# Attention scores from 32-row strips, with queries and keys laid out by role through a DRAM image

## Chip, cores and metric

The kernel runs on one core of a Trainium2 chip. The metric is the device time in microseconds (us) of one execution. Times of single instructions come from one profiled execution.

## What is computed

The layer takes x of 32 batches, 256 rows and 128 channels. First comes attention on the layer-normed x with 16 heads of 8 channels, a causal mask and a linear bias per head, then a mixture of 8 experts of which each row takes two. All inputs and outputs are float32.

```python
Q = (x @ W_Q.T).reshape(b, s, H, HD).transpose(0, 2, 1, 3)      # K, V likewise; H = 16, HD = 8
attn = jnp.einsum('bhqd,bhkd->bhqk', Q, K) / jnp.sqrt(jnp.float32(HD))
bias = slopes[:, None, None] * rel[None, :, :]                   # rel = min(k - q, 0)
attn = jnp.where(causal[None, None], attn + bias[None], -jnp.inf)
attn = jax.nn.softmax(attn, axis=-1)
out = jnp.einsum('bhqk,bhkd->bhqd', attn, V)
...
x = x + attention(layernorm(x))
x = x + experts(layernorm(x))      # rms norm, router, top 2 of 8, silu(a) * b @ W2
```

## The kernel before

The program is written by hand: each engine (SP for DMA issues, GpSimd as POOL, ScalarE as ACT, VectorE as DVE, TensorE as PE) has its own list of instructions and its own waits on semaphores, and takes them in that order. There are two stages, attention with routing, then the experts. The change lies in the first.

The first stage is a software pipeline over batches. In iteration i each engine calls `iteration(i, h, even)` for h = 0 and h = 1. A half (i, h) handles four groups of heads out of eight, named p or h, in several batches at once: the scores for the maximum of batch i + 1 go into the two banks of `s1`, the scores for the exponential of batch i into the two banks of `s2`, and projections, values, output and routing of other batches lie between them. A score of one half comes in three pieces u = 0, 1, 2, each of which fills both banks (b = 0, 1): u = 0 is the block of four heads with 128 columns each, u = 1 and 2 are two heads with 256 columns each. VectorE reduces each bank of `s1` to negated maxima (`maxima`, L562); TensorE transposes them (L907), ScalarE copies them to `maxT` (L456), and SP places them by DMA (L328) into rows of the queries, so that the second score comes out with the maximum subtracted. ScalarE then takes the exponential of each bank of `s2` (L472, L490) into `pk0` and `pk1`, and `weigh_values` (L845, L848) multiplies them with the values on 32-column strips of TensorE.

Four heads share a matmul. `project` makes 128 rows that hold four heads of 32 rows each: 4 rows of constants (L798, position and slopes) and three copies of the head's 8 channels, from a widened weight (L799). ScalarE rounds them to fp32r (`hi`, L460 and L484), VectorE adds the low parts in one of the copies (`stack`, L539) and copies each head of the keys into its own 32 rows of the otherwise zero `km` (`masked_keys`, L547); GpSimd does the same for the queries in `qm` (L372). A score is then one matmul of 128 rows and 512 columns (L811, L815, L828, L832), and behind it a mask is added by a bf16 matmul with the identity (L812, L817, L829, L835). `wait(pe, max_ready, ...)` and `wait(pe, exp_ready, ...)` hold the next piece of a bank until it has been reduced or exponentiated.

Of the kernel before, what the change touches and what calls it, by code (L numbers as in the profile page):

```python
# [15 lines left out]
def build_program(nc, x_in, wq_in, wk_in, wv_in, wo_in, const_f32, const_bf16, ln_w_in, wg_in, bg_in, w1a_in, b1_in,  # L16
                  w1b_in, w2_in, b2_in, route_f32, route_bf16, empty_in, result_rows_in, out):
    fp32 = mybir.dt.float32
    fp32r = mybir.dt.float32r
# [33 lines left out]
    with ctx:  # L53
# [8 lines left out]
        cf = sb("cf", [P, 3 + P], fp32)  # L62
        minus_half, lo_rows_q, lo_rows_k = cf[:, 0:1], cf[:, 1:2], cf[:, 2:3]
        ident = cf[:, 3:3 + P]
        mv_all = sb("mv_all", [P, TILES, 2], fp32)
        xs_dram = nc.dram_tensor("expert_inputs", [(E * REGION + EMPTY_TILES) * CHUNK, ROW], fp32, kind="Internal").ap()
        ys_dram = nc.dram_tensor("expert_outputs", [2 * TILES * P + (EMPTY_TILES + E) * CHUNK, D], fp32, kind="Internal").ap()
        w1 = sb("w1", [P, E, 2, F], fp32)
# [22 lines left out]
        with ExitStack() as part_a:  # L91
# [3 lines left out]
            wq = sba("wq", [P, NC, P], fp32)  # L95
            wk = sba("wk", [P, NC, P], fp32)
            wv = sba("wv", [P, D], fp32)
            wo = sba("wo", [P, D], fp32)
            cb = sba("cb", [P, P + 8 * P + S + 2 * NC * P], bf16)
# [3 lines left out]
            pos_rows = cb[:, 9 * P:9 * P + S]  # L103
            const_q = cb[:, 9 * P + S:9 * P + S + NC * P].rearrange("p (c m) -> p c m", c=NC)
            const_k = cb[:, 9 * P + S + NC * P:].rearrange("p (c m) -> p c m", c=NC)
# [7 lines left out]
            hi = sba("hi", [P, 2, 2, S], fp32r)  # L113
            qs = sba("qs", [P, NC, S], fp32r)
            ks = sba("ks", [P, 2, NC, S], fp32r)

            qm = [sba(f"qm{i}", [P, NC, NG, S], fp32r) for i in range(2)]
            km = sba("km", [P, NC, NG, S], fp32r)
            va = sba("va", [P, 2, NT, H, 32], fp32)
            negmax = sba("negmax", [P, NT, 2, NG], fp32)  # L120
            parts = sba("parts", [P, NT, NG, 2, 2], fp32r)
            maxT = sba("maxT", [4 * NG, 2, S], fp32r)
            pk0 = sba("pk0", [P, 2, NG, S], fp32)
            pk1 = sba("pk1", [P, 2, 2, NG, P], fp32)
# [67 lines left out]
            x_loaded = sem("x_loaded")  # L192
            rest_loaded = sem("rest_loaded")
# [10 lines left out]
            km_ready = sem("km_ready")  # L204
            qm_ready = sem("qm_ready")
            v_ps = sem("v_ps")
            v_ready = sem("v_ready")
            hi_k = sem("hi_k")
            hi_q = sem("hi_q")
            proj_k = sem("proj_k")  # L210
            proj_q = sem("proj_q")
            stack_k = sem("stack_k")
            stack_q = sem("stack_q")
# [20 lines left out]
            FIRST, LAST = -2, NB + 4  # L234
# [3 lines left out]
            def schedule(eng, iteration):  # L238

                def step(i):
                    for h in range(2):
                        iteration(i, h, even=i % 2 == 0)
                for i in range(FIRST, STEADY):
                    step(i)
                with eng.Fori(STEADY, NB - 4, 2) as i:
                    for h in range(2):
                        iteration(i, h, even=True)
                    for h in range(2):  # L250
                        iteration(i + 1, h, even=False)
                for i in range(NB - 4, LAST):
                    step(i)
# [12 lines left out]
            last_rows = (as_rows(pk0[:, :, :, :].rearrange("p c g s -> p (c g s)")),  # L266
# [16 lines left out]
            def pair_of(i, h):  # L283

                return i + 1 + h, 1 - h, 2 * i + 3 + h

# [3 lines left out]
            def _(sp):  # L290
# [4 lines left out]
                load_x(0, 2, x_loaded)  # L295

                sp.dma_start(cf[:, :], const_f32).then_inc(w_loaded, 16)
                sp.dma_start(cb[:, :], const_bf16).then_inc(w_loaded, 16)
                sp.dma_start(wq[:, :, :], wq_in).then_inc(w_loaded, 16)
                sp.dma_start(wk[:, :, :], wk_in).then_inc(w_loaded, 16)  # L300
                sp.dma_start(wv[:, :], wv_in).then_inc(w_loaded, 16)
                sp.dma_start(wo[:, :], wo_in).then_inc(w_loaded, 16)

# [6 lines left out]
                load_x(2, NB - 2, rest_loaded)  # L310

                for ab, src in enumerate((w1a_in, w1b_in)):
                    sp.dma_start(w1[:, :, ab, :], src.rearrange("e p f -> p e f")).then_inc(experts_loaded, 16)
                sp.dma_start(b1[:, :, :], b1_in).then_inc(experts_loaded, 16)

                sp.dma_start(xs_dram[E * REGION * CHUNK:, :], empty_in[E * CHUNK:, :]).then_inc(empty_filled, 16)

                def iteration(i, h, even):

                    n, p = i + h, 1 - h  # L320
                    if within(n):
                        g = 2 * i + 1 + h
                        buf = (0 if even else 1) if h == 0 else (1 if even else 0)
                        sp.wait_ge(qm_ready, g + 1)
                        sp.wait_ge(maxT_ready, g + 1)
                        for head in range(NG):
                            row = 32 * head + 28
                            sp.dma_start(qm[buf][row:row + 2, 2 * p:2 * p + 2, head, :].bitcast(fp32),  # L328
                                         maxT[4 * head:4 * head + 4, p, :].bitcast(fp32)
                                         ).then_inc(max_placed[p], 16)  # L330
                schedule(sp, iteration)


# [8 lines left out]
            def _(pool):  # L342
                def zero(buf):
                    return nc.gpsimd.memset(buf.bitcast(fp32), 0.0)

# [8 lines left out]

                def masked_queries(i, h, even):

                    g = 2 * i + 2 + h
                    buf = 1 if even else 0
                    pool.wait_ge(stack_q, g + 1)

                    wait(pool, s2_ps, 6 * (g - 3))

                    pool.wait_ge(rstd_ready, cap(i + 3, NB))
                    if picks_at(i, even):
                        if h == 0:
                            pool.wait_ge(scale_ready, i - 2)
                            wait(pool, scattered, 64 * (i - 5))
                        else:
                            wait(pool, scattered, 64 * (i - 4))
                    pool.sem_inc(turn_p, 1)  # L370
                    for head in range(NG):
                        last = nc.gpsimd.tensor_scalar(qm[buf][32 * head:32 * head + 32, 2 * h:2 * h + 2, head, :],  # L372
                                                       qs[32 * head:32 * head + 32, 2 * h:2 * h + 2, :].bitcast(fp32), 1.0,
                                                       0.0, ALU.mult, ALU.add)
                    last.then_inc(qm_ready, 1)
# [35 lines left out]
                def iteration(i, h, even):  # L411
                    if within(i + 1):
                        masked_queries(i, h, even)

                    wait(pool, qm_ready, cap(2 * i + 3 + h, HALVES))
                    if h == 1 and (not isinstance(i, int) or i + 3 < NB):
                        inverse_deviation(i + 3)
# [10 lines left out]
                zero(qm[0][:, :, :, :])  # L428
                zero(qm[1][:, :, :, :])
# [946 lines left out]
```

## Time and profile before

| | us |
|---|---|
| median of 3 runs | 1240.35 (1239.26 to 1241.06) |
| profiled execution, whole | 1238.6 |
| its span, first to last instruction | 1236.7 |
| TensorE busy | 1092.5 (88%) |
| VectorE busy | 928.1 (75%) |
| ScalarE busy | 558.2 (45%) |
| GpSimd busy | 528.3 (43%) |

Busy times are unions of an engine's instruction spans. A matmul's span includes latency in which the next matmul already streams, so a busy TensorE need not be streaming at its peak. The first stage fills about the first 745 us, then comes a stretch of routing tables and first loads, and the experts run from about 806 to 1200 us.

### The profile page before, as it was taken

What the parts mean: (1) busy time and instruction counts of PE and PEld (TensorE: products, weight loads), DVE (VectorE), ACT (ScalarE), POOL (GpSimd) and SP (SyncE); (2) the same over time, 40 slices, a digit from 0 to 9 for tenths busy, and PEclk for the clock granted to TensorE, in tenths of its full rate; (3) what the DMA queues carried; (4) which work ended last, traced back from release to release, by engine and by line L of the source; (5) the groups of instructions that cost most, each with busy time, mean ns of one, the idle gap of its engine ahead of it and who ended that gap; (6) DMA issues with size and microseconds to landing.
All of it is one profiled execution on the core that took longest, in us unless ns stands there. A gap on an engine that the chain in (4) does not pass through costs nothing. (4 is left out here: it accounts for less than half of the span.)

```text
span 1236.7 us, 27399 instructions
## 1 busy us (share of the span) xinstructions
PE 1092.5 (88%) x7876; PEld 774.7 (63%) x7877; DVE 928.1 (75%) x2357; ACT 558.2 (45%) x1054; POOL 528.3 (43%) x724
## 2 busy tenths in 40 slices
PE   4899999999999999999999997169999999999940
PEld 2566655655655655655555654158888888888840
DVE  5888888989989989989889985346656565665628
ACT  1455544544544544544544543034444444444425
POOL 4223254454454454554554553504334433443330
PEclk9899999999999999999999998579999999999985
DMA  9100000000000000000000000241121112111129
GB/s 311 75 3 3 3 20 7 15 19 3 17 19 3 17 19 1 19 19 1 19 19 2 20 21 19 78 159 57 54 60 54 56 55 59 54 56 54 43 96 337
DMA packets 48888, 60.18 MB, mean 49 GB/s; under 512 B 7536, under 2 KB 37360, under 8 KB 48560
## 3 DMA queue, kind: packets, MB, share of 16 engines
q1 hardware_dynamic: 39760, 40.80, 10.5%
q0 software_dynamic: 9088, 18.89, 4.6%
q8 instruction: 20, 0.33, 0.1%
q14 instruction: 20, 0.16, 0.0%
HBM read 35.54 MB, written 27.12 MB: 51 GB/s over the span
## 5 line engine op out<-in xcount | busy, mean ns | idle before, releaser
L372 POOL TENSOR_SCALAR qm<-qs 32x512 fp32r<-32x512 f32 x256 | 160.7, 628 | 232.6 <-DVE qs L539 180.4
L1125 POOL DMA_INDIRECT expert_outputs<-ys,result_now x156 | 149.4, 958 | 246.3 <-DVE ys L1227 208.7
L562 DVE TENSOR_REDUCE negmax<-s 128x2 f32<-128x512 f32 (+1 forms) x384 | 245.2, 680 | 6.4 <-issue 2.9
L1262 PE MATMUL ab_ps<-xhl,w_now 128*128 128x512 f32 x936 | 236.1, 401 | 3.2 <-DVE w_now L1221 2.7
L1198 DVE SCALAR_TENSOR_TENSOR hT<-ab_ps,bias_now,sa 128x512 f32<-128x512 f32 x156 | 117.0, 750 | 105.3 <-ACT sa L1153 66.8
L1262 PEld LDWEIGHTS ab_ps<-xhl,w_now 128*128 128x128 f32 x936 | 171.4, 190 | 37.1 <-DVE w_now L1221 4.0
L1153 ACT ACTIVATE sa<-ab_ps,bias_now 128x512 f32<-128x512 f32 x156 | 107.6, 690 | 192.4 <-PE ab_ps L1262 189.2
L490 ACT ACTIVATE pk<-s 128x512 f32<-128x512 f32 x256 | 139.5, 599 | 42.3 <-PE s L835 42.2
L1283 PEld LDWEIGHTS y_psb<-w,hT 128*128 128x128 f32 x1248 | 145.2, 192 | 4.5 <-issue 1.4
L1283 PE MATMUL y_psb<-w,hT 128*128 x1248 | 145.7, 275 | 1.0 <-DVE hT L1198 1.0
L407 POOL DMA_INDIRECT expert_inputs<-xrows,slot_now x112 | 109.7, 980 | 45.8 <-issue 34.2
L547 DVE CAST km<-ks 32x512 fp32r<-32x512 f32 x256 | 117.3, 458 | 5.5 <-DVE slot_now L680 2.9
L832 PE MATMUL s<-qm,ks 128*128 128x512 f32 x256 | 116.3, 505 | 0.5 <-ACT pk L472 0.3
L815 PE MATMUL s<-km,qs 128*128 128x512 f32 x256 | 109.2, 485 | 0.6 <-DVE negmax L562 0.6
L456 ACT CAST maxT<-x 16x256 fp32r<-16x256 f32 x64 | 23.2, 362 | 175.1 <-PE x L907 175.1
L539 DVE SCALAR_TENSOR_TENSOR ks<-hi,cf,x 128x512 fp32r<-128x512 f32 x64 | 47.8, 747 | 46.7 <-ACT hi L460 46.7
L845 PE MATMUL x<-pk,va 128*32 128x256 f32 x1024 | 81.8, 391 | 0.0
L811 PE MATMUL s<-km,qs 128*128 128x512 f32 x128 | 63.5, 517 | 19.6 <-DVE negmax L562 17.0
L798 PE MATMUL x<-cb 128*128 128x256 bf16 x256 | 71.0, 277 | 8.3 <-issue 3.7
L799 PE MATMUL x<-xnT,wk 128*128 128x256 f32 x256 | 75.8, 392 | 0.0
L799 PE MATMUL x<-xnT,wq 128*128 128x256 f32 x256 | 74.0, 385 | 0.0
L817 PE MATMUL s<-cb 128*128 128x256 bf16 x256 | 72.7, 284 | 0.0
(146 smaller groups left out, 1923.7 us busy)
## 6 DMA issues: line engine op xcount, KB each, us to landing
xg<-expert_inputs SPq DMA_DIRECT2D x39, 264.0 KB, 2.8
yg<-expert_outputs SPq DMA_DIRECT2D x32, 256.0 KB, 4.1
w<-in_dram SPq DMA_DIRECT2D x3, 2048.0 KB, 14.3
qm<-maxT SPq DMA_DIRECT2D x256, 4.0 KB
out_dram<-xs SPq DMA_DIRECT2D x16, 256.0 KB, 4.1
xs<-in_dram SPq DMA_DIRECT2D x1, 3840.0 KB, 16.7
expert_outputs<-ys,result_now POOLq DMA_INDIRECT x156, 2.2
expert_inputs<-in_dram SPq DMA_DIRECT2D x8, 264.0 KB, 4.8
```

Source lines behind the costliest of these rows:

```text
L372: last = nc.gpsimd.tensor_scalar(qm[buf][32 * head:32 * head + 32, 2 * h:2 * h + 2, head, :], qs[32 * head:32 * head + 32, 2 * h:2 * h + 2 ...
L407: nc.gpsimd.indirect_dma_start(xs_dram, bass.IndirectOffsetOnAxis(slots[:, choice, t:t + 1], 0), rows[:, t, choice, :], None).then_inc(sca ...
L490: nc.scalar.activation(pk0[:, u - 1, 2 * b:2 * b + 2, :].rearrange("p h q -> p (h q)"), s2[:, b, :], ACT.Exp).then_inc(exp_ready, 1)
L547: last = nc.vector.tensor_copy(km[32 * head:32 * head + 32, 2 * p:2 * p + 2, head, :], ks[32 * head:32 * head + 32, par, 2 * p:2 * p + 2, :])
L562: reduce(dst, src, AX.X, ALU.max, negate=True).then_inc(max_ready, 1)
L799: last = nc.tensor.matmul(dst, w[:, ch, :], xnT[:, par, :], start=False, stop=True)
L815: nc.tensor.matmul(s1[:, b, :], qs[:, c, P:S], km[:, c, 2 * b:2 * b + 2, :], start=True, stop=False)
L832: nc.tensor.matmul(s2[:, b, :], ks[:, par, c, 0:P], qm[par][:, c, 2 * b:2 * b + 2, :], start=True, stop=False)
L1125: nc.gpsimd.indirect_dma_start(ys_dram, bass.IndirectOffsetOnAxis(result_now[:, 1 - s, t:t + 1], 0), ys[:, 1 - s, t, :], None).then_inc(y_ ...
L1198: stt(hT[:, s, c, :], ab_ps[c % 2][1][:, :], bias_now[:, s, FC + c:FC + c + 1], sa[:, c % 2, :], ALU.add, ALU.mult).then_inc(h_ready, 1)
L1262: last_i = nc.tensor.matmul(ab_ps[c % 2][ab][:, :], w1_now[:, s, wpart, ab, c * P:(c + 1) * P], xhl[:, s, xpart, :], start=m == 0, stop=m ...
L1283: last_i = nc.tensor.matmul(y_psb[o][:, t * D:(t + 1) * D], hT[:, o, c, t * P:(t + 1) * P], w2[:, bass.ds(e[0] * F + c * D, D)], start=c = ...
```

## The change

Queries and keys are no longer widened by the projection. One projection of 128 channels each (`by_dim` order) gives both in one bank; ScalarE rounds it to `hi`, VectorE subtracts to get `lo`, and SP writes six blocks (high and low parts in their roles) to `image` in DRAM and reads them back, 24 rows per head group, into `qk`. There each group of heads has its own 32 rows: 24 rows of roles, 2 rows of keys' bias, 2 rows for the maxima. The bias of the keys is a table computed on the host and loaded once. A score is now one matmul per head on a 32-row strip, with 26 or 28 rows, two strips alternately, each into its own bank. The masks of both scores come first in each piece, and the scores accumulate on them. `km`, `qm`, `qs`, `ks`, `masked_keys`, `masked_queries` and `stack` are gone. The normalised rows come one iteration earlier (FIRST is -3), the values of a half are weighed in one piece at the start of the next half, x is loaded in groups of four batches, and the expert weights are loaded one expert per iteration.

```diff
-            def project(q, par, p):
-                w, const = ((wk, const_k), (wq, const_q))[q]
-                for c in range(2):
-                    ch = 2 * p + c
-                    dst = X[1 + q][:, c * S:(c + 1) * S]
-                    nc.tensor.matmul(dst, const[:, ch, :], pos_rows, start=True, stop=False)
-                    last = nc.tensor.matmul(dst, w[:, ch, :], xnT[:, par, :], start=False, stop=True)
-                last.then_inc(proj_q if q else proj_k, 1)
+            def project(par):
+                nc.tensor.matmul(X[1][:, 0:S], wq[:, :], xnT[:, par, :], start=True, stop=True)
+                nc.tensor.matmul(X[1][:, S:2 * S], wk[:, :], xnT[:, par, :], start=True, stop=True).then_inc(proj_ps, 1)
...
+            def scores(bank, of, to, par, p, rows, u, done):
+                if u == 0:
+                    spans = [(c, slice(0, P) if to else slice(P, S), slice(c * P, (c + 1) * P)) for c in range(NC)]
+                else:
+                    spans = [(2 * u - 2 + j, slice(0, S), slice(j * S, (j + 1) * S)) for j in range(2)]
+                block = slice(0, P) if (u == 0) == bool(to) else slice(P, S)
+                for c, moving, columns in spans:
+                    for b in range(2):
+                        row = 32 * (2 * p + b)
+                        last = nc.tensor.matmul(bank[:, b, columns], qk[row:row + rows, par, of, c, block],
+                                                qk[row:row + rows, par, to, c, moving], start=False,
+                                                stop=columns.stop == 2 * S, skip_group_check=True)
+                        if columns.stop == 2 * S:
+                            last.then_inc(done, 1)
...
+                def both(u):
+                    if within(i + 1):
+                        masks_for_max(g_m, u)
+                    if within(i):
+                        masks_for_exp(g_e, u)
+                    if within(i + 1):
+                        if u == 0:
+                            pe.wait_ge(qk_placed[h], 32 * (i + 2))
+                        scores(s1, 0, 1, 1 - par, h, ROLES + 2, u, s1_ps)
+                    if within(i):
+                        if u == 0:
+                            pe.wait_ge(max_placed[h], 32 * (i + 1))
+                        scores(s2, 1, 0, par, h, ROLES + 4, u, s2_ps)
...
+            def low_parts(n):
+                dve.wait_ge(hi_ready, n + 1)
+                wait(dve, image_written, 96 * n)
+                tt(lo[:, :, :], X[1][:, :].rearrange("p (w s) -> p w s", w=2), hi[:, :, :].bitcast(fp32),
+                   ALU.subtract).then_inc(lo_ready, 1)
...
+            def read_roles(n, par, p):
+                for b in range(2):
+                    g = 2 * p + b
+                    sp.dma_start(qk[32 * g:32 * g + ROLES, par, :, :, :].rearrange("r w c s -> r w (c s)").bitcast(fp32),
+                                 image[par, :, :, g * NC * S:(g + 1) * NC * S].rearrange("w r x -> r w x")
+                                 ).then_inc(qk_placed[p], 16)
```

TensorE, in a half with h = 0, from the second piece of the first score on (`s` is `s1` or `s2`, `cb` holds the constants and masks). Before:

```order
L815 MATMUL s<-km,qs 128x512 [waits max_ready]
L817 MATMUL s<-cb 128x2x128
L815 MATMUL s<-km,qs 128x512 [waits max_ready]
L817 MATMUL s<-cb 128x2x128
L798 MATMUL x<-cb 128x256 [waits maxT_ready]
L799 MATMUL x<-xnT,wq 128x256
L798 MATMUL x<-cb 128x256
L799 MATMUL x<-xnT,wq 128x256
L832 MATMUL s<-qm,ks 128x512 [waits exp_ready]
L835 MATMUL s<-cb 128x2x128
L832 MATMUL s<-qm,ks 128x512 [waits exp_ready]
L835 MATMUL s<-cb 128x2x128
```

After, from the projection, which now stands ahead of the second pieces, to the third piece:

```order
L773 MATMUL x<-xnT,wq 128x256 [waits xnT_ready,on_ready]
L774 MATMUL x<-xnT,wk 128x256
L912 MATMUL x<-cf,on 128x128 [waits lg_taken,v_ready,on_ready]
L912 MATMUL x<-cf,on 128x128
L782 MATMUL s<-cb 128x2x128 [waits max_ready] x2
L782 MATMUL s<-cb 128x2x128 [waits exp_ready] x2
L806 MATMUL s<-qk 128x256 x8
L926 MATMUL x<-wo,onT 128x128 [waits onT_ready]
L926 MATMUL x<-wo,onT 128x128
L782 MATMUL s<-cb 128x2x128 [waits max_ready] x2
L782 MATMUL s<-cb 128x2x128 [waits exp_ready] x2
L806 MATMUL s<-qk 128x256 x8
```

The wait for the exponentials has moved ahead of the first score's matmuls, the masks ahead of the scores, and between the two pieces only the two matmuls of the output (L926) are left.

ScalarE, the same half. Before:

```order
L456 CAST maxT<-x 16x256 [waits max_placed0,maxT_ps]
L460 CAST hi<-x 128x512 [waits stack_k,proj_k]
L465 COPY oT<-x 128x512 [waits oq_ps,pv_ps]
L472 ACTIVATE pk<-s 128x512 [waits s2_ps,pv_ps]
L472 ACTIVATE pk<-s 128x512 [waits s2_ps]
```

After:

```order
L466 CAST maxT<-x 16x256 [waits max_placed1,maxT_ps]
L471 COPY oT<-x 128x512 [waits oq_ps,pv_ps]
L477 ACTIVATE pk<-s 128x512 [waits s2_ps,pv_ps]
L477 ACTIVATE pk<-s 128x512 [waits s2_ps]
L482 CAST hi<-x 128x512 [waits image_written,proj_ps]
L485 COPY onT<-x 128x256 [waits onT_ps]
```

`hi` has moved from the second place to behind the first two exponentials; the second `hi` of the half (L484) is gone.

SP, one iteration after (`roles` is `image`); before, a half had four DMAs of `maxT` and nothing else:

```order
L326 DMA qk<-roles 24x2x1024
L370 DMA qk<-maxT 2x4x256 [waits maxT_ready]
L370 DMA qk<-maxT 2x4x256
L339 DMA roles<-hi 128x256 [waits hi_ready,qk_placed0,qk_placed1]
L340 DMA roles<-hi 128x256
L341 DMA roles<-hi 128x256
L342 DMA roles<-hi 128x256
L345 DMA roles<-lo 128x256 [waits lo_ready]
L346 DMA roles<-lo 128x256
```

The six writes stand behind the maxima of h = 0, and the reads of the next batch's first half wait for them in h = 1.

## Rows read from the trace of the kernel before

**Rows 1.** The page: its first line and the busy time of TensorE.

```profile
span 1236.7 us, 27399 instructions
...
PE 1092.5 (88%) x7876; PEld 774.7 (63%) x7877; DVE 928.1 (75%) x2357; ACT 558.2 (45%) x1054; POOL 528.3 (43%) x724
```

**Rows 2.** Two stretches of 62 us: busy time per engine, granted clock, DMA share, GB/s.

```profile
434.00:496.00 62.00, 58.41 (x467) 35.71 (x459) 54.92 (x159) 28.75 (x60) 31.38 (x49) 1.00 0.04 11
744.00:806.00 62.00, 24.83 (x221) 17.18 (x219) 26.52 (x128) 11.06 (x22) 29.39 (x38) 0.67 0.19 61
```

**Rows 3.** The maxima's copy on ScalarE, all 64: duration, first and last start.

```profile
L456 ACT CAST maxT<-x x64: 362/362/363, 31.4 to 747.2; 16x256 fp32r<-16x256 f32 x64
```

**Rows 4.** TensorE in order of time: start, duration (us), line, operation, tile, count.

```profile
438.73 0.39 PE L829 MATMUL s<-cb 128*128 128x512 bf16 x1
...
439.63 0.28 PE L817 MATMUL s<-cb 128*128 128x256 bf16 x1
439.67 0.48 PE L815 MATMUL s<-km,qs 128*128 128x512 f32 x1
439.99 0.28 PE L817 MATMUL s<-cb 128*128 128x256 bf16 x1
440.11 0.27 PE L798 MATMUL x<-cb 128*128 128x256 bf16 x1
440.22 0.60 PE L799 MATMUL x<-xnT,wq 128*128 128x256 f32 x2
```

**Rows 5.** TensorE, same columns, around the matmuls on 32-column strips.

```profile
444.23 0.28 PE L835 MATMUL s<-cb 128*128 128x256 bf16 x1
444.44 0.64 PE L845 MATMUL x<-pk,va 128*32 128x256 f32 x8
444.89 0.40 PE L848 MATMUL x<-pk,va 128*32 128x128 f32 x8
445.23 0.66 PE L974 MATMUL x<-cf,oT 128*128 128x128 f32 x4
```

**Rows 6.** TensorE's weight loads, same columns: 32-column strips, and full width.

```profile
432.08 0.16 PEld L845 LDWEIGHTS x<-pk,va 128*32 128x32 f32 x8
...
422.07 0.97 PEld L862 LDWEIGHTS x<-wg,xfT 128*128 128x128 f32 x8 [0.53 <-ACT xfT L503]
```

**Rows 7.** ScalarE and VectorE in order of time, same columns.

```profile
402.99 0.59 ACT L460 CAST hi<-x 128x512 fp32r<-128x512 f32 x1 [1.07 <-PE x L799]
403.48 0.59 ACT L465 COPY oT<-x 128x512 f32<-128x512 f32 x1
403.95 1.10 ACT L472 ACTIVATE pk<-s 128x512 f32<-128x512 f32 x2
...
403.71 0.75 DVE L539 SCALAR_TENSOR_TENSOR ks<-hi,cf,x 128x512 fp32r<-128x512 f32 x1 [0.64 <-ACT hi L460]
404.38 0.60 DVE L524 TENSOR_SCALAR xn<-xs,mean_var,rstd 128x128 f32 x2
404.89 1.28 DVE L562 TENSOR_REDUCE negmax<-s 128x2 f32<-128x512 f32 x2
...
418.04 1.61 DVE L621 TENSOR_SCALAR xrows<-xs,mv_all,scale 128x128 f32 x4
```

**Rows 8.** The start: two issues of SP, VectorE's wait, the first score matmul.

```profile
6.05 0.43 SPq L308 DMA_DIRECT2D ln_w<-in_dram  x1
6.52 0.43 SPq L309 DMA_DIRECT2D bg<-in_dram  x1
...
10.88 0.75 DVE L691 TENSOR_SCALAR wg<-wg,ln_w 128x8 f32<-128x8 f32 x1 [1.90 <-DMA bg<-in_dram]
...
20.09 0.47 PE L811 MATMUL s<-km,qs 128*128 128x512 f32 x1 [2.58 <-DVE qs L539]
```

**Rows 9.** The page's DMA issues: count, KB each, median us from issue to landing.

```profile
xg<-expert_inputs SPq DMA_DIRECT2D x39, 264.0 KB, 2.8
yg<-expert_outputs SPq DMA_DIRECT2D x32, 256.0 KB, 4.1
```

More of the change, by code:

```diff
@@ L246, in schedule @@
                     step(i)
[L247 removed]
+                with eng.Fori(STEADY, NB - 6, 2) as i:
                     for h in range(2):
@@ new lines, in iteration @@
+                def iteration(i, h, even):
+                    par = 0 if even else 1
+                    if h == 0 and within(i + 1):
+                        sp.wait_ge(image_written, 96 * (i + 2))
+                        sp.sem_inc(turn_s, 1)
+                        wait(sp, s2_ps, 12 * i)
+                        sp.sem_inc(turn_s, 1)
+                        read_roles(i + 1, 1 - par, 1)
+                    if h == 1 and within(i + 2):
+                        sp.wait_ge(image_written, 96 * (i + 3))
+                        sp.sem_inc(turn_s, 1)
+                        wait(sp, s2_ps, 6 * (2 * i + 1))
+                        sp.sem_inc(turn_s, 1)
+                        read_roles(i + 2, par, 0)
@@ L320, in iteration @@
                     n, p = i + h, 1 - h
                     if within(n):
[L322 to L329, printed above, removed]
+                        sp.wait_ge(maxT_ready, 2 * i + 2 + h)
@@ L330, in iteration @@
+                        sp.sem_inc(turn_s, 1)
+                        buf = par if h == 0 else 1 - par
+                        for b in range(2):
+                            row = 32 * (2 * p + b) + ROLES + 2
+                            sp.dma_start(qk[row:row + 2, buf, 0, :, :].bitcast(fp32),
+                                         maxT[2 * NC * b:2 * NC * (b + 1), p, :].bitcast(fp32)
                                          ).then_inc(max_placed[p], 16)
+                    if h == 0 and within(i + 2):
+                        write_roles(i + 2, par)
@@ L353, in inverse_deviation @@
                                             ALU.pow).then_inc(rstd_ready, 1)
[L355 to L375, printed above, removed]
                 def scale_group(i):
@@ L411, in iteration @@
                 def iteration(i, h, even):
[L412 to L417, printed above, removed]
+                    if h == 1 and (not isinstance(i, int) or i + 4 < NB):
+                        inverse_deviation(i + 4)
                     if h == 1 and not even and (not isinstance(i, int) or 3 <= i < LAST - 1):
@@ L838, in weigh_values @@
[L838 to L850 removed]
+                        mask(s2[:, b, :], causalT, u, 0)
@@ new lines, in weigh_values @@
+                def weigh_values(g, p, par):
+                    pe.wait_ge(exp_ready, 6 * g + 6)
+                    wait(pe, oT_ready, g)
+                    for b in range(2):
+                        first_head = NC * (2 * p + b)
+                        for c in range(NC):
+                            nc.tensor.matmul(X[0][32 * c:32 * c + 32, b * S:(b + 1) * S], va[:, par, 0, first_head + c, :],
+                                             pk0[:, p, b, c, :], start=True, stop=False)
+                        for c in range(NC):
+                            last = nc.tensor.matmul(X[0][32 * c:32 * c + 32, b * S + P:(b + 1) * S],
+                                                    va[:, par, 1, first_head + c, :], pk1[:, p, b, c, :],
+                                                    start=False, stop=True)
@@ L916, in iteration @@
-                    if within(i):
-                        scores_for_exp(i, g_e, h, par, 0)
+                    if h == 0 and within(i + 2):
+                        wait(pe, on_ready, 2 * i - 2)
+                        pe.wait_ge(xnT_ready, i + 3)
+                        project(par)
                     if h == 0 and within(i - 2):
```

384 lines of the change are left out of this document (154 added, 230 removed).

## The prediction

> **What bounds the kernel now.** I read the busy times first. TensorE is busy 1092.5 of 1236.7 us [rows 1]; in the attention stage 58.4 of every 62 us at a granted clock of 1.00 (2.4 GHz), with VectorE close behind at 54.9 [rows 2]. The change touches that stage alone (the expert stage, from about 806 us on, keeps its instructions), so its unit of time is a half iteration: one batch, eight heads. The copy of the maxima runs once per half, 64 times, first at 31.4 and last at 747.2 us [rows 3]: (747.2 - 31.4) / 63 = 11.36 us per half, 45.4 us for the four halves (even and odd i, h = 0 and 1) after which the pattern repeats.
>
> Then I read TensorE in order of time. Durations there overlap, so a matmul's price is the distance of its end from the end before it. An fp32r score of 512 columns costs 0.24 (439.91 to 440.15), a diagonal mask of 256 columns 0.12 (440.27), a constant of the projection 0.11 (440.38), an fp32 projection in two passes 0.44 (440.82), a full mask 0.11 more than a diagonal one, so 0.23 [rows 4]. The reader should see that these ends follow without holes: before, TensorE is fed by its own stream, because the four parts of a projection lie between a score and the next one on the same bank.
>
> **TensorE's work, part by part (per half).** Scores and masks before: 12 scores of 0.24, 4 masks of 0.23, 8 of 0.12, together 4.76. Projections: 4 constants and 4 channels of 256 columns, 4 x (0.11 + 0.44) = 2.20. After, the masks stay (1.88). The projection is two matmuls per batch, 0.44 per half: 1.76 saved. The 12 scores become 32 matmuls on 32-row strips, 16 of 128 columns and 16 of 256, alternately on two strips and two banks. The trace has no 32-row strip. Its nearest rows are the 32-column strips: a pass of 256 columns takes 0.22 (half of the 0.44 above), eight in turn 1.76, and yet the eight of L845 end 0.64 after the first starts, so four strips run at once [rows 5]. Each score matmul also has a weight load of 128 columns: full-width loads come (0.97 - 0.19) / 7 = 0.11 apart, but eight strip loads fit in 0.16 us [rows 6], so strips load side by side. I take pairs at once: 0.11 per pair of 128 columns, 0.12 per pair of 256, hence 0.44 + 0.24 + 0.24 = 0.92 per bank pair and 1.84 for both scores. If loads go in turn, it is 16 x 0.11 = 1.76 and 3.52; nothing excludes that, and it is the upper end.
>
> Two passes of 256 and two of 128 columns on four strips at once stream 0.64 and take 0.78 (444.51 to 445.29), so entering strips costs up to 0.14; the four transposes behind them take 0.60 (445.89) for 0.5, so leaving costs 0.10 [rows 5]. I take 0.12 and 0.10, 0.7 for three visits per half. "TensorEngine Tiling (Array Packing)" of the Trainium skill, section Key Properties, says that a change of tiling mode drains TensorE, and these rows show what such a drain costs here. That masks of both scores stand first keeps it to three visits, and joining the two halves of the value matmuls saves one (0.24). TensorE's work falls by 4.76 + 2.20 + 0.24 - 1.88 - 0.44 - 1.84 - 0.7 = 2.3 us per half. Elsewhere the masked keys and both stackings leave VectorE and the masked queries leave GpSimd; one subtraction per batch comes.
>
> "TensorE: Matmul & The Clock Gate" of the Trainium skill, Part 3, lets matmuls on different row strips run at once and reports 3.07 times for four; by such a rule alone this change is a gain. Its section LDWEIGHTS says that a load takes the same time with 32 rows as with 128, which speaks against it, for loads rise from 12 to 32.
>
> **The waits that replace the work.** Each score has two banks. Now both banks of a score end together, and the next masks, at the head of TensorE's next piece, wait until VectorE has reduced both (1.28) and ScalarE has exponentiated both (1.10) [rows 7]. The projection that covered this is gone. I lay one half out from the first value matmul, t = 0, with the durations of [rows 7], where starts show that back-to-back instructions overlap (ScalarE 0.47 to 0.51 apart, VectorE 0.67 and 0.51).
>
> h = 0: value matmuls to 1.42, four masks 2.34, entry 2.46, scores 2.90 and 3.34, exit 3.44, the maxima's transposes 3.68; 0.28 later (latency 0.17, ScalarE's start 0.11) ScalarE copies maxT (0.26), oT (0.48), exponentiates twice: done at 5.80; hi follows, done at 6.30. VectorE starts the subtraction at 6.43 (as 0.75 long, L539), xn at 7.10, the maxima of u = 1 at 7.61, done 8.89. Only then, at 9.01, can the masks of u = 2 be finished: masks 9.37, entry 9.49, scores 9.97, ScalarE from 10.25 to 11.35, value matmuls of the next half at 11.51. For odd i the picks between VectorE's steps add an estimated 0.4: 11.9.
>
> h = 1: no hi, no subtraction. Exponentials 5.80, mask and entry 6.09, scores of u = 1 seen at 6.61, maxima done 7.89. Odd i: the values wait for place_taken, two short linked operations (my estimate 0.45), end at 8.75; masks 9.23, entry and scores 9.83, 0.28, 1.10 and 0.16: 11.4. Even i: scaled rows take 1.61 [rows 7] to 9.41, then four transposes (10.0), four of oT and two of xn (10.75), ScalarE copies xnT and then xfT (0.28 + 0.30 + 0.59: 11.9), router 1.0: 12.9.
>
> Four halves: 11.5 + 12.9 + 11.9 + 11.4 = 47.7 against 45.4, 0.57 per half, x 63 = **+36 us**: the work falls by 2.3 and the idle time grows by 2.9.
>
> **The start.** SP's issues stand 0.47 apart, and the gain of Wg waits for the last one, whose data free VectorE at 10.88 [rows 8]. After, eight issues, a DRAM copy (3 assumed), eight of keys and six more precede it: 0.7 + 3.8 + 3 + 6.6 + 4.3 = 18.4, 7.5 later. Then the first image: six issues 2.8, landing 3.5 (between the 2.8 and 4.1 of [rows 9]), two issues 0.9, landing 2.8, against stacking and masking before: 5.5 longer. The first two halves, without exponentials, shorten by some 3. Sum **+10 us**; below, 0 if the first halves shorten more; above, 18.
>
> In the steady state the image is hidden: hi at 6.3, issues to 9.1, landed 4.1 later (13.2, 1.7 into the next half), read 0.9 + 2.8 (5.4), first needed 2.5 into the half after: 8.6 us of cover. Beyond that, each microsecond counts once per batch. The granted clock stays, I assume, since no stall exceeds about 2 us; the row with TensorE busy 24.8 of 62 shows 0.67 [rows 2].
>
> The profiled execution took 1238.6 us outside its span of 1236.7; the median of the runs, 1240.35, is 1.7 above. 1238.6 + 36 + 10 + 1.7 = **1286 us**.
>
> **Rivals.** (a) Loads in turn: +0.44 on each score of u = 0, +0.20 on u = 1 and 2. Along the chain above that is 1.28 for each h = 0, 1.48 and 1.10 for h = 1: 5.14 / 4 x 63 = 81 us more, 1367. For it: full-width loads 0.11 apart; against: the strip loads [rows 6]. (b) The other side, covered stalls: if idle time per half grows by less than 2.3 - 10 / 63 = 2.1 us, the kernel is faster; with none it is 1240 - 2.3 x 63 + 10 = 1105. It needs ScalarE or VectorE to reach the two-bank steps 0.7 us earlier per half than in my layout; VectorE does have less in all (two stackings of 0.75 per half [rows 7] and the key copies go). The packing rule cited above leads here. Against it: my layout has no engine's sum in it, only one chain through all three. (c) The image lands late: up to 15.5 us for the write and the read together (4.1 + 2.8 and the cover) cost nothing; 18 would cost 2.5 per batch, 80 in all, about 1366. Against it: [rows 9], and DMA 4% busy [rows 2]. (d) Both effects cancel within 0.2%.
>
> **How the numbers follow.** Chain as laid out 0.50; (a) 0.18; (b) 0.22; (c) 0.05; (d) 0.05. About 0.2% is what a measurement of this kernel tells from no change. So faster 0.22, same 0.05, slower 0.73. The chain's own range is 1255 to 1320 (0.4 us per half and 8 us of start either way). The range 1200 to 1375 leaves out about half of (b) below, and the far part of (a) and (c) above.
>
> **What would show it.** Right: maxT starts 11.9 us apart on average; TensorE's busy time down by over 100 us while the stage is longer; VectorE waiting about 0.6 us or more for hi; masks of u = 2 waiting for negmax; the first maxT near 41 us. Score weight loads in one bank pair of u = 0 within about 0.5 us speak for pairs, 0.9 for (a). Wrong: maxT under 11.3 us apart, waits on qk_placed, or a granted clock under 1.00 in the stage.

## The result and the profile after

The changed kernel takes 1435.61 us (median of 4 runs, 1431.7 to 1441.95), the kernel before 1240.03 us beside it: a ratio of 1.158, 95% interval [1.154, 1.163]. It is slower, as forecast, but by 196 us and not by 46; 1435.6 lies above the whole range.

The page of the changed kernel: span, busy times, then the 40 slices of TensorE's busy share and of its granted clock, in tenths.

```profile
span 1429.9 us, 27516 instructions
...
PE 1176.2 (82%) x8516; PEld 838.6 (59%) x8517; DVE 725.9 (51%) x2004; ACT 501.2 (35%) x958; POOL 357.9 (25%) x468
...
PE   2888888888888888888888888860899999999960
...
PEclk9977687768676777667776767665899999999985
```

Against [rows 1], VectorE lost 202 us of work and TensorE gained 84, although it has less to do. The last line says why: in the attention stage (slices 3 to 27) the granted clock shows 6 to 8 tenths. The stretch of [rows 2], and the copy of the maxima that [rows 3] showed, once per half:

```profile
434.00:496.00 62.00, 53.75 (x420) 34.25 (x422) 31.18 (x100) 20.75 (x44) 15.63 (x23) 0.69 0.25 69
```

```profile
L466 ACT CAST maxT<-x x64: 362/362/363, 41.5 to 931.2; 16x256 fp32r<-16x256 f32 x64
```

The copies stand (931.2 - 41.5) / 63 = 14.12 us apart, 11.36 before. The span's 193.2 us more are 10.1 ahead of the first copy (41.5 against 31.4), 63 x 2.76 = 173.9 in the steady part, and 9.2 behind the last copy. The forecast had 10, 36 and 0.

One half of the changed kernel on TensorE in order of time (start, duration, line, tiles, count):

```profile
503.73 0.51 PE L782 MATMUL s<-cb 128*128 128x256 bf16 x3 [0.31 <-DVE negmax L548]
504.17 0.74 PE L806 MATMUL s<-qk 26*128 26x256 f32 x8
504.84 0.66 PE L945 MATMUL x<-cf,oT 128*128 128x128 f32 x4
506.07 0.91 PE L819 MATMUL x<-pk,va 128*32 128x256 f32 x8 [0.58 <-ACT pk L491]
506.74 0.68 PE L822 MATMUL x<-pk,va 128*32 128x128 f32 x8
507.16 1.10 PE L819 MATMUL x<-pk,va 128*32 128x256 f32 x8
508.02 0.68 PE L822 MATMUL x<-pk,va 128*32 128x128 f32 x8
508.62 1.56 PE L779 MATMUL s<-cb 128*128 128x512 bf16 x4
510.12 1.11 PE L806 MATMUL s<-qk 26*128 26x128 f32 x16
511.15 0.39 PE L895 MATMUL x<-cf,parts 128*16 128x128 f32 x2
...
513.04 0.28 PE L782 MATMUL s<-cb 128*128 128x256 bf16 x1 [0.60 <-ACT pk L477]
```

and the granted clock of the same time (the column ahead of the last two):

```profile
504.00:506.00 2.00, 1.50 (x15) 1.00 (x13) 1.66 (x7) 1.06 (x2) 0.00 (x0) 1.00 0.46 160
...
507.00:508.00 1.00, 1.00 (x16) 0.60 (x12) 0.25 (x1) 0.00 (x0) 0.00 (x0) 0.50 0.53 193
508.00:509.00 1.00, 1.00 (x13) 0.35 (x6) 0.00 (x0) 0.00 (x0) 0.00 (x0) 0.50 0.71 147
509.00:510.00 1.00, 1.00 (x4) 0.30 (x2) 0.00 (x0) 0.00 (x0) 0.00 (x0) 0.64 0.07 12
510.00:512.00 2.00, 2.00 (x24) 1.61 (x23) 1.19 (x2) 0.35 (x2) 0.00 (x0) 1.00 0.00 0
...
517.00:518.00 1.00, 1.00 (x6) 1.00 (x6) 1.00 (x3) 0.99 (x2) 0.00 (x0) 0.50 0.22 25
```

Read the two together. Up to 506 the clock is full (2.4 GHz); in that time TensorE has had several short waits and scores on 32-row strips. Then the clock stands at half (1.2 GHz), just when the values and the next masks are due: eight value matmuls take 1.10 us, where [rows 5] had 0.64, and four masks 1.56. It rises again near 509.7, during the last of those masks, and is at half again at 517. No wait of TensorE between 503 and 513 us reaches 1 us.

"TensorE: Matmul & The Clock Gate" of the Trainium skill, Part 1, says that in the three kernels measured for it the clock took two values only, 1.2 and 2.4 GHz, and none between. The trace agrees: fractions stand only where a step falls inside a stretch (0.64 above), and the stage's 0.69 is a mixture of the two.

The work laid on strips came out as forecast. TensorE's weight loads in the stretches at full clock:

```profile
504.17 0.54 PEld L806 LDWEIGHTS s<-qk 26*128 26x128 f32 x8
...
510.11 0.97 PEld L806 LDWEIGHTS s<-qk 26*128 26x128 f32 x16 [0.51 <-issue]
```

From the first start to the last, less one load of about 0.19: (0.54 - 0.19) / 7 = 0.050 and (0.97 - 0.19) / 15 = 0.052 us per load, two per 0.11. Rival (a), loads in turn, is out.

### The profile page after: what moved, and what is told of

Read it like the earlier page. It is cut to its first block and busy times, and to the rows that moved or that the text cites. A ratio compares the mean times of both kernels' runs of the same rounds, so it can differ in the third digit from the quotient of the medians.

```text
span 1429.9 us, 27516 instructions
## 1 busy us (share of the span) xinstructions
PE 1176.2 (82%) x8516; PEld 838.6 (59%) x8517; DVE 725.9 (51%) x2004; ACT 501.2 (35%) x958; POOL 357.9 (25%) x468
## 5 line engine op out<-in xcount | busy, mean ns | idle before, releaser
L806 PE MATMUL s<-qk 26*128 26x128 f32 (+3 forms) x2048 | 202.6, 333 | 7.7 <-DMA qk<-roles 7.7
L782 PE MATMUL s<-cb 128*128 128x256 bf16 x512 | 131.7, 319 | 91.0 <-DVE negmax L548 54.1
L491 ACT ACTIVATE pk<-s 128x512 f32<-128x512 f32 x256 | 139.0, 594 | 183.5 <-PE s L806 183.5
L806 PEld LDWEIGHTS s<-qk 26*128 26x128 f32 (+1 forms) x2048 | 159.1, 222 | 73.6 <-issue 56.6
L819 PE MATMUL x<-pk,va 128*32 128x256 f32 x1024 | 136.9, 625 | 8.9 <-ACT pk L491 3.6
L782 PEld LDWEIGHTS s<-cb 128*128 128x128 bf16 x512 | 52.0, 105 | 152.9 <-DVE negmax L548 84.6
L779 PE MATMUL s<-cb 128*128 128x512 bf16 x256 | 92.9, 499 | 1.0 <-DVE negmax L548 1.0
L822 PEld LDWEIGHTS x<-pk,va 128*32 128x32 f32 x1024 | 51.8, 174 | 55.3 <-issue 54.5
L822 PE MATMUL x<-pk,va 128*32 128x128 f32 x1024 | 81.8, 407 | 0.0
L477 ACT ACTIVATE pk<-s 128x512 f32<-128x512 f32 x128 | 67.8, 576 | 0.6 <-PE s L806 0.6
L945 PE MATMUL x<-cf,oT 128*128 128x128 f32 x256 | 67.7, 417 | 0.0
```

The lines of the kernel that those rows point to most:

```text
L491: nc.scalar.activation(pk0[:, h, b, 2 * u - 2:2 * u, :].rearrange("p c q -> p (c q)"), s2[:, b, :], ACT.Exp).then_inc(exp_ready, 1)
L782: nc.tensor.matmul(diag, ident_bf, pattern[:, 0:2 * P], start=True, stop=False, skip_group_check=True)
L806: last = nc.tensor.matmul(bank[:, b, columns], qk[row:row + rows, par, of, c, block], qk[row:row + rows, par, to, c, moving], start=False, ...
L819: nc.tensor.matmul(X[0][32 * c:32 * c + 32, b * S:(b + 1) * S], va[:, par, 0, first_head + c, :], pk0[:, p, b, c, :], start=True, stop=False)
L822: last = nc.tensor.matmul(X[0][32 * c:32 * c + 32, b * S + P:(b + 1) * S], va[:, par, 1, first_head + c, :], pk1[:, p, b, c, :], start=Fal ...
```

## The experiments

Two theories were to be told apart. The **holes** alone: TensorE's waits for VectorE and ScalarE let the clock fall. The **strips** too: matmuls that use 32 rows or 32 columns of the array keep the clock up less than full ones, so that holes cost the clock here what they did not cost before. Beside them stood smaller suspects: the image through DRAM, the order of the masks, the place of the low parts. Ratios are against the kernel before, timed on the same chip.

**Filling the holes.** Added to the changed kernel, in TensorE's three waits of each half, is full-width bf16 work that nothing reads:

```diff
+                def filler(bank, n):
+                    for _ in range(n):
+                        nc.tensor.matmul(bank[:, :], ident_bf, causal, start=True, stop=True)
...
+                    if within(i + h):
+                        pe.wait_ge(maxT_ready, g_e + 2)
+                        filler(X[2], 6 if h else 4)
                     both(1)
+                    if within(i + h):
+                        filler(X[2], 5 if h else 6)
```

(and 3 or 4 ahead of the values, 5 ahead of the router).

> The changed kernel with 12 to 19 extra mask-sized matmuls (512 bf16 columns, 0.22 us each at 2.4 GHz) per half put into TensorE's three waits; they write a bank that is overwritten afterwards. Theory A (the waits bring the granted clock down to 1.2 GHz, and that is the miss of 149 us): granted clock near 1.00 in the attention stage, maxT about 12.0 to 12.3 us apart instead of 14.1, 1300 to 1320 us. Rival B (the clock falls because of the 32-row strips themselves, or the clock is not what costs): clock still 0.7 to 0.8, the extra matmuls come on top, 1450 us or more.

Measured: 1275.69 us, 1.029 [1.028, 1.031]; 160 us less than the changed kernel, with more work. Its stretch and its copies of the maxima:

```profile
434.00:496.00 62.00, 59.91 (x570) 38.09 (x571) 36.33 (x119) 24.24 (x52) 13.49 (x21) 1.00 0.25 73
```

```profile
L466 ACT CAST maxT<-x x64: 361/361/363, 42.1 to 780.9; 16x256 fp32r<-16x256 f32 x64
```

The clock is 1.00, as the theory of the waits expected; the time is shorter than the 1300 to 1320 us expected with it. A half takes (780.9 - 42.1) / 63 = 11.73 us, where the forecast's chain had 11.93. The same value matmuls and masks are back at full-clock prices (L823 and L779 here are L819 and L779 above; the masks come in a group of three):

```profile
504.96 0.64 PE L823 MATMUL x<-pk,va 128*32 128x256 f32 x8
...
505.63 0.61 PE L823 MATMUL x<-pk,va 128*32 128x256 f32 x8
...
506.62 0.81 PE L779 MATMUL s<-cb 128*128 128x512 bf16 x3 [0.16 <-issue]
507.36 1.11 PE L810 MATMUL s<-qk 26*128 26x128 f32 x16
```

So the low clock is what the forecast lacked: it costs (14.12 - 11.73) x 63 = 151 us, and rather more, since the filler's own time is in the 11.73. The forecast's chain is confirmed less well than its sum. TensorE is busy 59.9 of 62 us here and hardly waits, because filler stands where the waits were. And half by half, between copies of the maxima, the four are 11.1, 13.2, 11.3 and 12.0 us, for 11.5, 12.9, 11.9 and 11.4 forecast: misses of 0.3 to 0.6 that cancel in the sum.

**The low parts later.** VectorE's subtraction and the normalisation go behind the maxima of u = 1, so that it doesn't wait for ScalarE's hi:

```diff
-                    if h == 0 and within(i + 2):
-                        low_parts(i + 2)
...
-                    if h == 0 and within(i + 3):
-                        normalise(i + 3)
                     pick(3)
                     if within(i + 1):
                         maxima(g, 1)
+                    if h == 0 and within(i + 2):
+                        low_parts(i + 2)
+                    if h == 0 and within(i + 3):
+                        normalise(i + 3)
```

> The subtraction (lo) and the normalised rows stand behind the maxima of u = 1 on VectorE, nothing else. Theory A (one chain through three engines sets each half): the h = 0 halves lose 0.7 to 1.2 us, 22 to 40 us in all, 1395 to 1415 us. Rival B (TensorE's own stream at the low clock sets the half, the waits lie beside it): within 5 us of 1436.

Measured: 1356.78 us, 1.095 [1.093, 1.096]; 79 us less than the changed kernel, more than expected. Half by half it is (858.8 - 41.2) / 63 = 12.98 us. The granted clock of its stretch is 0.78, of its span 0.83 against 0.79, so shortening one wait brought back clock as well.

**The masks apart again.** In all three pieces the masks of `s2` return to between the two scores:

```diff
                             masks_for_max(g_m, u)
-                        if within(i):
-                            masks_for_exp(g_e, u)
-                        if within(i + 1):
...
                         if within(i):
+                            masks_for_exp(g_e, u)
```

> The masks of s2 stand between the two scores again instead of ahead of both, so the first score no longer waits for the exponentials, at the price of three more entries and exits of strips (0.22 each) per half. Theory A (chain): the maxima come 1 to 2 us earlier in each half but the exponentials still gate u = 2, and 0.66 us of switches come on top: between 1410 and 1440. Rival B (the joint order is the main cause of the waits): below 1380.

Measured: 1431.48 us, 1.155 [1.153, 1.156], an interval that overlaps the changed kernel's, and within the 1410 to 1440 expected. At this clock the order of the masks does not matter; at full clock it was not tried.

**No image.** From the third batch on the image is neither written nor read.

```diff
+                    if not (isinstance(n, int) and n < 2):
+                        sp.sem_inc(qk_placed[p], 32)
+                        return
...
+                        sp.wait_ge(lo_ready, n + 1)
+                        sp.sem_inc(image_written, 96)
+                        return
```

> From the third batch on the image is neither written nor read: SP counts the semaphores up itself after the same waits. The scores then use the first two batches' queries and keys, so the output is not the reference's. Theory A (the image is hidden behind 8 us of cover): within 6 us of 1436. Rival B (its DMAs are waited for, or disturb the other engines' memory traffic): 30 us or more faster.

Measured: 1433.80 us, 1.156 [1.154, 1.158]. Its DMA share falls from 0.25 to 0.04 and its clock stays as low:

```profile
434.00:496.00 62.00, 52.55 (x421) 34.11 (x425) 30.56 (x100) 20.56 (x44) 15.54 (x22) 0.70 0.04 13
```

In the steady state the trip through DRAM costs nothing that the times show. In the changed kernel its writes land in 1.9 and 1.8 us, and of 2048 score matmuls the waits on the image sum to 7.7 us, all of it ahead of the first one, at the start. Rival (c) is out.

```profile
roles<-hi SPq DMA_DIRECT2D x128, 128.0 KB, 1.9
...
roles<-lo SPq DMA_DIRECT2D x64, 128.0 KB, 1.8
```

**Another order, nothing added.** The value matmuls go between the scores of u = 1 and u = 2; the copy of oT and VectorE's work for other batches go behind what TensorE waits for:

```diff
                     both(1)
...
+                    if within(i - 1 + h):
+                        pe.wait_ge(v_ready, i + h)
+                        weigh_values(g_e - 1, 1 - h, par if h else 1 - par)
+                    both(2)
```

> The changed kernel with its own work put into the waits, no extra instructions: the value matmuls stand between the scores of u = 1 and u = 2, the copy of oT on ScalarE behind the exponentials of u = 1, lo and the normalised rows behind the maxima of u = 1, the attention sum behind those of u = 2. Theory A (the waits cost, directly and through the clock): a half of 9.4 to 10.3 us at a granted clock near 1.00, 1140 to 1200 us, faster than the kernel before; where holes are left the clock falls now and then, up to 1260. Rival B (the strips cost the time): above 1350.

Measured: 1218.32 us, 0.983 [0.981, 0.984]: 1.7% under the kernel before. A half is (717.5 - 41.7) / 63 = 10.73 us, the clock of the stretch 0.89. That misses the full clock and the 9.4 to 10.3 us expected with it, and lies in the range given for a clock that falls now and then:

```profile
434.00:496.00 62.00, 56.44 (x558) 38.60 (x557) 42.02 (x134) 29.38 (x62) 19.21 (x27) 0.89 0.33 94
```

**Filler with the low parts later.** The first two edits together, whole; of each its main lines:

```diff
+                        filler(X[2], 5 if h else 6)
...
                         maxima(g, 1)
+                    if h == 0 and within(i + 2):
+                        low_parts(i + 2)
```

> The extra matmuls in the waits (as in the first experiment) and lo with the normalised rows behind the maxima of u = 1. Theory A: at the full clock the chain of an h = 0 half shortens by about 1 us, of h = 1 not at all, but the extra matmuls then overshoot a little: 1245 to 1260 us. Rival (at the full clock the chain laid out is not what sets the half): within 5 us of 1276.

Measured: 1273.09 us, 1.026 [1.024, 1.028], clock 1.00, little better than with filler alone: not the 1245 to 1260 expected, but where the rival had put it. A half is (775.3 - 41.0) / 63 = 11.66 us. The filler itself had become the end of a wait: six matmuls ran on where TensorE could have gone on,

```profile
519.27 1.47 PE L786 MATMUL x<-cb 128*128 128x512 bf16 x6
520.58 0.61 PE L935 MATMUL x<-wo,onT 128*128 128x128 f32 x4
```

so the next version cut it:

```diff
-                        filler(X[2], 5 if h else 6)
+                        filler(X[2], 5 if h else 1)
```

> As the experiment with extra matmuls and lo behind the maxima of u = 1, but with 1 instead of 6 extra matmuls ahead of u = 2 in h = 0, where the profile shows them running past the end of the wait. Theory A (the chain sets the half, and only the surplus of extra matmuls hid what moving lo gains): 1235 to 1255 us at a granted clock near 1.00. Rival (lo is not on the chain): 1270 or more.

Measured: 1260.27 us, 1.017 [1.015, 1.018], a little above what was expected; clock still 1.00, half (764.9 - 41.3) / 63 = 11.49 us. With the clock held, moving the low parts is worth 0.07 us per half with all the filler (11.73 to 11.66), and together with the five matmuls cut 0.24. Without filler the same move was worth 14.12 - 12.98 = 1.14: the larger part came through the clock.

**Holes without the strips.** The kernel before, with each reduction of a maximum made twice, so that TensorE waits for VectorE; no score matmul is on strips:

```diff
+                            dst, spare = negmax[:, 0, b, :], spare_max[:, 0, b, :]
...
+                        reduce(spare, src, AX.X, ALU.max, negate=True)
```

> The kernel BEFORE, with each reduction to maxima done twice (once into a spare buffer): VectorE gets about 3.6 us more per half and TensorE waits for it; no 32-row strips. Theory A (waits bring the clock down, whatever the matmuls are): granted clock clearly below 1.00 in the stage, and more than the 13.5 to 14 us per half that VectorE's sum alone gives, 1400 us or more. Rival B (the strips bring it down): granted clock 1.00, 1370 to 1400 us.

Measured: 1421.07 us, 1.146 [1.144, 1.149]; a half takes (928.7 - 35.7) / 63 = 14.17 us, about as long as in the changed kernel.

```profile
L457 ACT CAST maxT<-x x64: 361/361/363, 35.7 to 928.7; 16x256 fp32r<-16x256 f32 x64
```

Then three times:

```diff
+                        reduce(spare2, src, AX.X, ALU.max, negate=True)
```

> The kernel BEFORE with each reduction done three times, so that TensorE waits still longer; no 32-row strips. Theory A: the granted clock falls further than with two reductions (0.97), to 0.8 or less in the stage. Rival B (strips needed for the fall): it stays above 0.93. The time is VectorE's in both cases, about 18 us per half, 1640 to 1700 us.

Measured: 1618.40 us, 1.306 [1.304, 1.308], less than the 1640 to 1700 expected. The same stretch, first of the one with two reductions, then of the one with three:

```profile
434.00:496.00 62.00, 53.21 (x388) 31.08 (x387) 57.84 (x146) 24.30 (x50) 24.82 (x37) 0.93 0.03 11
```

```profile
434.00:496.00 62.00, 45.82 (x312) 26.94 (x317) 59.10 (x146) 19.04 (x39) 22.56 (x35) 0.89 0.03 10
```

With three, TensorE is idle 16.2 of 62 us, twice the changed kernel's 8.3, and the clock is 0.89 where that has 0.69; the two theories had named 0.8 or less and above 0.93, so neither is met. For the seven stretches of 62 us between 310 and 744 us (idle time and clock are means of the seven, the waits are those that the profile lists in all of them):

| | TensorE idle, of 62 us | its waits, 310 to 744 us | granted clock |
|---|---|---|---|
| two reductions | 9.8 | 116, 66.0 us in all | 0.95 |
| three reductions | 16.0 | 99, 112.0 us | 0.89 |
| changed kernel | 9.1 | 118, 60.5 us | 0.72 |

Waits without row strips do lower the clock (in one stretch, from 496 us on, to 0.83). With three reductions TensorE stands 2.55 us; about a microsecond after it has gone on, the clock falls, and a score of 512 columns takes 0.78 us where it had taken 0.47:

```profile
450.28 0.47 PE L836 MATMUL s<-qm,ks 128*128 128x512 f32 x1
450.60 0.28 PE L839 MATMUL s<-cb 128*128 128x256 bf16 x1
453.43 0.68 PE L892 MATMUL x<-wv,xnT 128*128 128x128 f32 x4 [2.55 <-DVEq L680]
...
455.31 0.78 PE L836 MATMUL s<-qm,ks 128*128 128x512 f32 x1
```

But such waits cost the clock 0.05 and 0.11, a sixth and two fifths of the 0.28 that it loses in the changed kernel. The kernel with two reductions is the closest match: its halves, its idle time and the number and mean length of its waits (0.57 us, for 0.51) are about those of the changed kernel, and its clock is 0.95.

**Filling the holes with strips.** The first experiment again, with the added matmuls on one strip of rows (24 rows, 512 columns) in place of full width, the router's apart:

```diff
+                            nc.tensor.matmul(bank[:, :].rearrange("p (c s) -> p c s", c=2), qk[row:row + ROLES, par, 0, 0, 0:P],
+                                             qk[row:row + ROLES, par, 1, 0:2, :], start=True, stop=True)
```

> The first experiment with its extra matmuls in the three waits made from one 32-row strip each (24 rows, 512 columns, fp32r) instead of full width, in the same number and places; those ahead of the router stay full width. Theory A (only the waits bring the clock down): the same as with full-width ones, 1270 to 1300 us, granted clock near 1.00. Rival B (strips bring it down): granted clock clearly lower, 1350 us or more.

Measured: 1582.74 us, 1.279 [1.275, 1.282]; a half takes (1077.5 - 41.7) / 63 = 16.44 us.

```profile
434.00:496.00 62.00, 60.63 (x430) 39.69 (x434) 28.27 (x93) 18.39 (x40) 10.49 (x17) 0.75 0.20 59
```

TensorE is busy 60.6 of 62 us at a clock of 0.75; with full-width filler it was busy 59.9 at 1.00. The clock even falls where TensorE has hardly waited (0.16 and 0.08 us between 507 and 524):

```profile
521.83 0.61 PE L782 MATMUL s<-cb 128*128 128x256 bf16 x4
522.37 0.74 PE L816 MATMUL s<-qk 26*128 26x256 f32 x8
522.96 1.45 PE L791 MATMUL x<-qk 24*128 24x512 f32 x5
524.34 1.03 PE L782 MATMUL s<-cb 128*128 128x256 bf16 x4
```

```profile
523.00:524.00 1.00, 1.00 (x7) 0.70 (x5) 1.00 (x2) 0.85 (x2) 0.00 (x0) 0.99 0.00 0
524.00:525.00 1.00, 1.00 (x6) 0.43 (x4) 1.00 (x5) 0.50 (x2) 0.00 (x0) 0.50 0.00 0
```

The same four masks take 0.61 at 521.8 and 1.03 at 524.3 (granted clock 1.00 up to 524, 0.50 behind it), and between them lies nothing but strips. So the kind of matmul has a share of its own, and the theory of the holes alone falls. The two fillers differ in type as well, fp32r and bf16; full-width fp32r scores fill the kernel before, at 1.00 [rows 2], but fp32r filler at full width was not run. At half clock these filler matmuls also last longer than the wait they stand in, so the time of this kernel, unlike its clock, says little of the changed one.

**The new order with a little filler.** Three filler matmuls ahead of the scores of u = 1 in each h = 1, one or two at the end of a half, four ahead of the router:

```diff
+                    if within(i + h):
+                        pe.wait_ge(maxT_ready, g_e + 2)
+                        filler(X[2], 3 if h else 0)
...
+                        filler(X[0], 4 if h == 1 and picks_at(i, even) else (1 if h else 2))
```

> The reordered kernel with a few extra mask-sized matmuls in the holes that its profile still shows: 3 ahead of the pieces u = 1 in h = 1, 2 or 1 at the end of a half, 4 ahead of the router. Theory A (the rest of its time is the clock falling in these holes): granted clock 0.97 or more in the stage, a half of 9.6 to 10.0 us instead of 10.7, 1150 to 1175 us. Rival: the extra matmuls cost what they save, 1210 to 1225.

Measured: 1154.80 us (5 runs, 1151.07 to 1161.52), 0.931 [0.929, 0.933]. It is the fastest version here, 6.9% under the kernel before. Time and half are as expected, the clock is not: it is 0.92 to 1.00 in the stretches between 310 and 682 us, for 0.97 or more.

```profile
434.00:496.00 62.00, 59.45 (x597) 39.86 (x601) 42.88 (x137) 29.20 (x61) 22.95 (x35) 0.92 0.32 93
```

```profile
L466 ACT CAST maxT<-x x64: 362/362/363, 40.5 to 665.1; 16x256 fp32r<-16x256 f32 x64
```

A half is 9.91 us: 63 x (11.36 - 9.91) = 91 us less than before, 9 given back at the start and 5 behind the last copy, which leaves the 77 by which the profiled spans differ (1236.7 and 1159.6). What the change promised is there once the waits are covered and the clock holds for most of the stage. More busy time did not mean a higher clock here either: this kernel is busy 59.5 of 62 us at 0.92, the one with the trimmed filler, which has more full-width filler among its strips, 58.2 at 1.00:

```profile
434.00:496.00 62.00, 58.19 (x577) 37.84 (x585) 37.49 (x124) 24.72 (x53) 12.58 (x19) 1.00 0.26 80
```

## Why the prediction was wrong

- **The step that failed** is "The granted clock stays, I assume, since no stall exceeds about 2 us". It fell to 0.69 to 0.75 in the stretches of 62 us between 310 and 744 us, and filler that covered the waits brought it back to 1.00. The premise on the stalls held (the longest wait listed for TensorE there is 1.5 us), what I took from it did not. The steady part missed by (14.12 - 11.93) x 63 = 138 us of the 149.6 between 1286 and 1435.6; 9 more came behind the last copy of the maxima, where I had forecast nothing (with filler, at full clock, 3.5 of them remain: 1273.9 - 780.9, against 489.5 before); the rest is the median's distance from the profiled execution. The row that I had cited for the clock, TensorE busy 24.8 of 62 at 0.67 [rows 2], led me to judge by busy share and length of stall. The changed kernel is busy 53.8 of 62 and still has 0.69; the kernel before with two reductions, busy 53.2, has 0.93, so the kind of work counted too.
- **The chain through three engines** came out near its sum at full clock, 11.73 us per half with filler against 11.93, but its four halves missed by 0.3 to 0.6 us each and cancelled, and filler had taken the place of its waits; how long it is at full clock without filler no run shows. Its link from hi over the subtraction to the masks of u = 2 was real: 18.3 us of waits of L534 for hi between 400 and 700 us, 1.14 us per half when moved, most of it through the clock.
- **TensorE's work.** Pairs of loads were right, 0.11 per pair. Both scores of u = 0 with the entry took 1.05 us (510.18, the masks' end, to 511.23) for 1.00 forecast, both of u = 2 took 0.67 (504.24 to 504.91) for 0.60. The sign "TensorE's busy time down by over 100 us" did not come: it rose by 84, since at half clock the same work lasts longer; in the reordered kernel without filler it fell by 55, to 1037.2.
- **The start** came out right, first copy at 41.5, forecast near 41, but by luck. The gain of Wg came 4.3 later (15.21 against 10.88 [rows 8]), not 7.5; the first score came 10.5 later (30.56 against 20.09), not 13; and the first two halves gave back 0.4, not 3. **The image** was hidden, as the run without it shows.

```profile
15.21 0.23 DVE L675 TENSOR_SCALAR wg<-wg,ln_w 128x8 f32<-128x8 f32 x1 [8.05 <-DMA bg<-in_dram]
...
30.56 1.11 PE L806 MATMUL s<-qk 26*128 26x128 f32 x8 [7.73 <-DMA qk<-roles]
```

- **The rivals.** (a) and (c) did not happen. (b), covered stalls, did not either in this order; with the order changed and some filler the kernel reached 1155, where the rival had named 1105 for all stalls covered. None of them had the clock, though I had listed "a granted clock under 1.00 in the stage" among the signs against me. A listed sign without a price was the fault: had I priced it, at the 0.67 of [rows 2], the upper end would have moved far beyond 1375.
- **Still open:** how the loss divides between holes and strips in the changed kernel. With full-width scores, about the same waits as in the changed kernel cost 0.05 of the clock and not 0.28; strip filler in place of full-width filler gave 0.75; and full-width filler restores 1.00, but it both fills the holes and thins out the strips. The waits also stand at other places among the matmuls in the two kernels. Of the strips I varied only row strips; whether the value matmuls' column strips weigh the same was not measured.

"TensorEngine Tiling (Array Packing)" of the Trainium skill, section Key Properties, says that different tiles can load weights and multiply in parallel. The loads 0.05 us apart agree. As a rule on throughput it held here; the time was lost elsewhere.

## What to carry to other kernels

When a change takes work away from an engine that was fed without holes, price the clock as well as the waits: lay out the chain at full clock, then ask what the stage costs with the part in holes at half. Work packed on strips of 32 rows can make this worse: with strip filler TensorE was busy 98% of the time and still granted 0.75. Cover the waits first by order (it gave 217 us here), and only then with full-width filler matmuls, no longer than the wait; as long as the clock is low, an edit's gain shows through the clock and is no measure of its place on the chain.

## What the runs showed of the hardware

- The granted clock fell to half in a stage whose single waits on TensorE mostly stay under 1 us: 0.72 on average in the changed kernel, idle 9.1 of 62 us. With full-width scores it was 0.95 at 9.8 us idle in about as many waits, and 0.89 at 16.0.
- With fp32r filler on one row strip a busy TensorE was granted 0.75 (busy 60.6 of 62), with full-width bf16 filler 1.00 (busy 59.9): 1583 against 1276 us for the same program otherwise.
- fp32 weight loads of 128 columns to two row strips in turn stream 0.05 us apart, against 0.11 for full-width loads [rows 6].
- Changing to row strips cost an estimated 0.17 to 0.19 us (1.05 less 0.88, and 0.67 less 0.48, with the prediction's prices for pairs), and leaving them 0.09 (scores end 504.91, four transposes 0.59 later for 0.5 of streaming).
- A 128 KB write from SBUF to DRAM landed 1.9 us after its issue in the changed kernel.
